# Moving the best-expert sweep, the mixing products and the row norms within the steps of a fused attention and routing kernel

## The diff under test

The eight operations that find the best expert (argmax) move on VectorE from the second quarter of a step to the first, and their scratch columns from bank 1 to banks 0 and 1. The row statistics move from the second quarter to the third. Head 4's mixing product moves from VectorE's fourth quarter to ScalarE's second; ScalarE's heads 5 and 6 then come in the third quarter and head 7 in the fourth, behind the exponential. ScalarE's row norms (`norm`) run in the second and third quarter in place of the third and fourth, and the turning of the normed rows comes ahead of that of the context on TensorE and ScalarE. GpSimd's split of the bias columns waits for two semaphores of their own, given by the copies of these columns, in place of those given behind the copies of the values.

```diff
 # GpSimd
-                    after(b_va, g + 1)
-                    after(b_vv, g + 1)
+                    after(b_cfa, g + 1)
+                    after(b_cfv, g + 1)
                     after(b_cbtr, g)
                     nc.gpsimd.tensor_copy(cb3[:, 0], cbf[:, :, 0:H]).then_inc(b_cbs, 1)
...
 # ScalarE
-                    if t in (2, 3) and runs(0):
-                        norm(u, par % 2, (2 * t - 4, 2 * t - 3))
+                    if t == 2 and runs(0):
+                        norm(u, par % 2, (2, 3))
                     if runs(S2):
                         n = (u - S2) * T + t
                         need(act, b_sub, n + 1)
...
-                        nc.scalar.activation(cbf[:, 0:2, :], src[:, :, D:VX], ACT.Copy)
+                        nc.scalar.activation(cbf[:, 0:2, :], src[:, :, D:VX], ACT.Copy).then_inc(b_cfa, 1)
...
-                    if t in (1, 2) and runs(S1):
-                        for h in ((5, 6), (7,))[t - 1]:
+                    if t > 0 and runs(S1):
+                        for h in ((4,), (5, 6), (7,))[t - 1]:
                             ins = nc.scalar.activation(kmix[:, k1, h, :], kt[:, k1, :], ACT.Copy, scale=mix_sb[:, h:h + 1])
-                        if t == 2:
+                        if t == 3:
                             ins.then_inc(b_kma, 1)
+                    if t == 1 and runs(0):
+                        norm(u, par % 2, (0, 1))
+                    if t == 3 and runs(0):
+                        norm_turned(u, par % 2)
                     if t == 3 and runs(S3):
                         need(act, c_tr, g3 + 1)
                         need(act, c_wd, g3)
                         nc.scalar.activation(ctxt[:, :], bank[2][:, :], ACT.Copy).then_inc(c_ct, 1)
-                    if t == 3 and runs(0):
-                        norm_turned(u, par % 2)
...
 # TensorE: the prefix sums of the routing, where no context of this step stands ahead
                             need(pe, b_cn, T * NG)
+                            need(pe, c_z, ARGMAX * (g5 + 1))
                             need(pe, c_rt, ROUTE * (g5 - 1) + 4)
...
+                    if t == 3 and runs(0):
+                        need(pe, b_va, g1 + 1)
+                        turn_norm(g0, k0)
                     if t == 3 and runs(S3):
                         need(pe, b_cn, T * g3 + T)
...
-                    if t == 3 and runs(0):
-                        need(pe, b_va, g1 + 1)
-                        turn_norm(g0, k0)
...
 # VectorE
-                        if t == 3 and runs(S1):
-                            mix(4, last=True)
                         dve.wait_ge(b_mx, n + 1)
...
-                    elif t == 3 and runs(S1):
-                        mix(4, last=True)
...
-                        v_.tensor_copy(cbf[:, 2:4, :], src[:, :, D:VX])
+                        v_.tensor_copy(cbf[:, 2:4, :], src[:, :, D:VX]).then_inc(b_cfv, 1)
...
                         for h in (1, 2, 3):
-                            mix(h, last=False)
+                            mix(h, last=h == 3)
...
-                    if t == 1:
-                        chosen(1)
+                    if t == 0:
+                        chosen(1, 2)
                     if t == 2:
                         routed(1)
                     if t == 3:
                         routed(5)
                     if runs(s):
                         v_.reciprocal(rden[:, tt % 2, :, :], cp[:, :, :, DH]).then_inc(b_rd, 1)
-                    if t == 1:
-                        chosen(2)
+                    if t == 0:
+                        chosen(3, 4, 5, 6, 7, 8)
+                    if t == 2:
+                        routed(2, 3)
                         row_stats(0)
-                        chosen(3)
+                        routed(4)
                         row_stats(2)
-                        chosen(4, 5, 6, 7, 8)
-                    if t == 2:
-                        routed(2, 3, 4)
```

More of the change, by code:

```diff
@@ L207, in build @@
         b_q = sem("b_q"); b_qt = sem("b_qt"); b_k = sem("b_k"); b_kt = sem("b_kt")
-        b_kmv = sem("b_kmv"); b_kma = sem("b_kma"); b_v = sem("b_v"); b_va = sem("b_va"); b_vv = sem("b_vv")
+        b_kmv = sem("b_kmv"); b_kma = sem("b_kma"); b_cfa = sem("b_cfa"); b_cfv = sem("b_cfv"); b_v = sem("b_v"); b_va = sem("b_va"); b_vv = sem("b_vv")
         b_sc = sem("b_sc"); b_mx = sem("b_mx"); b_sub = sem("b_sub"); b_exp = sem("b_exp"); b_ptr = sem("b_ptr")
@@ L1043, in _ @@
             at = [bank[0][:, c0 + i * T * E:c0 + (i + 1) * T * E].rearrange("p (t e) -> p t e", t=T) for i in range(2)]
[L1044 to L1047, removed]
+            c1 = c0 + 2 * T * E
+            c2 = c1 + T * (E + 1)
+            zc = bank[0][:, c1:c2].rearrange("p (t e) -> p t e", t=T)
+            zm = bank[0][:, c2:c2 + T * E].rearrange("p (t e) -> p t e", t=T)
+            r4 = [bank[i // 2][:, c2 + T * E + i % 2 * T:c2 + T * E + (i % 2 + 1) * T] for i in range(4)]
             def argmax(g, kr, n):
```

## The computation

```python
def tok(x):                       # 8 heads of width 16, d = 128
    h = (x - mean) * rsqrt(var + 1e-6) * ln_gamma + ln_beta
    return gelu(h.reshape(B, S // 4, 4 * E) @ W + b)

def attn(x, Wq, Wk, Wv, Wb, mixing, Wd, bd):
    q, k, v = x @ Wq.T, x @ Wk.T, heads(x @ Wv.T)
    scores = einsum('bld,hd,bsd->bhls', q, mixing, k)
    cb = einsum('bsd,hd->bhs', x, Wb)
    probs = softmax((scores + cb[:, :, None, :]) / sqrt(d / h))
    return (probs @ v) @ Wd.T + bd

def ffn(x):                       # idx1: the best expert, gate1: its share
    probs = softmax(x @ w_gating)
    idx1, gate1 = argmax(probs), max(probs) / (max(probs) + second(probs) + 1e-9)
    y = gelu(layernorm(x) * gamma @ w1[idx1]) @ w2[idx1]
    return gate1 * y

h = tok(x)
h = h + attn(layernorm(h))
h = h + ffn(layernorm(h))
```

## The kernel as it stood

| | |
|---|---|
| time, median of 3 runs | 565.12 us (564.69 to 565.22) |
| profiled execution | 564.0 us, span 562.2 us |
| mean granted TensorE clock | 0.981 |
| busy: PE / DVE / ACT / POOL | 488.4 / 400.5 / 356.3 / 364.7 us |
| scores L840 | 256 matmuls, mean 630 ns |
| subtraction L1264 | 64 x, mean 688 ns |
| maximum L1259 | 64 x, mean 686 ns; idle before them 36.0 us, most of it for PE L843 |
| exponential L644 | 64 x, mean 627 ns; idle before them 41.0 us, for DVE L1264 |

### Profiler output for the unedited kernel

How to read it: one execution, slowest core, us unless ns; L and a number is a source line. 1 busy time by engine, 2 the same in 40 slices (tenths; PEclk the granted TensorE clock), 3 DMA queues, 4 the chain that set the end, 5 groups by cost and what they waited for, 6 DMA issues and landing times.

```text
span 562.2 us, 15528 instructions
## 1 busy us (share of the span) xinstructions
PE 488.4 (87%) x4183; PEld 373.1 (66%) x4184; DVE 400.5 (71%) x1400; ACT 356.3 (63%) x777; POOL 364.7 (65%) x606
## 2 busy tenths in 40 slices
PE   2779999987899999988997889987869999999992
PEld 1679899963445555545554455554559999999991
DVE  6867888724689888889887888889866555555550
ACT  1669999976777676677664767665456455454450
POOL 5747878824444477877776777777576765565662
PEclk9989999997999999999999999999999999999997
DMA  8547666800000000000000000000556322222220
GB/s 318 152 114 178 173 174 187 234 1 1 2 0 3 1 18 14 17 16 21 22 11 11 20 19 15 14 21 11 130 173 184 105 72 67 68 71 61 69 62 6
DMA packets 32636, 39.91 MB, mean 71 GB/s; under 512 B 5296, under 2 KB 19250, under 8 KB 32578
## 3 DMA queue, kind: packets, MB, share of 16 engines
q1 hardware_dynamic: 27648, 30.43, 19.7%
q0 software_dynamic: 4256, 8.53, 4.5%
q10 hardware_dynamic: 674, 0.27, 0.2%
HBM read 29.88 MB, written 9.66 MB: 70 GB/s over the span
## 4 chain that ended last, share of the span: by engine, by line
PE 56%; DVE 19%; issue 10%; ACT 6%; POOL 5%; DMA 1%; SPq 0%; DVEq 0%; POOLq 0%; ACTq 0%
PE bank L807 11%; PE bank L795 11%; PE bank L720 6%; PE bank L840 5%; DVE xs L1230 3%; PE bank L733 3%; POOL rs L416 3%; DVE mx L1259 3%; PE bank L857 3%; PE bank L911 3%; PE bank L898 3%; PE bank L868 3%; PE bank L912 2%; PE bank L822 2%; PE bank L783 2%
## 5 line engine op out<-in xcount | busy, mean ns | idle before, releaser
L436 POOL DMA_INDIRECT rows<-row,pos x64 | 67.6, 1056 | 28.9 <-issue 22.9
L534 POOL DMA_INDIRECT out<-eo_b,er_b x53 | 56.9, 1074 | 41.6 <-DVE eo_b L1201 25.0
L840 PE MATMUL bank<-xs,qt 128*64 128x512 f32 x256 | 70.5, 630 | 6.0 <-DVE xs L1230 5.6
L807 PE MATMUL bank<-w_sb,xs 128*128 x552 | 73.3, 276 | 2.7 <-DVE xn_area L1201 2.3
L720 PE MATMUL bank<-tok_area 128*128 128x128 f32 x512 | 70.5, 282 | 0.0
L1259 DVE TENSOR_REDUCE mx<-bank 128x8 f32<-128x512 f32 x64 | 43.9, 686 | 36.0 <-PE bank L843 32.9
L807 PEld LDWEIGHTS bank<-w_sb,xs 128*128 128x128 f32 x552 | 67.2, 192 | 3.4 <-issue 3.2
L720 PEld LDWEIGHTS bank<-tok_area 128*128 128x128 f32 x512 | 65.3, 196 | 1.5
L644 ACT ACTIVATE pe_<-pr 128x512 f32<-128x512 f32 x64 | 40.1, 627 | 41.0 <-DVE pr L1264 40.7
L636 ACT ACTIVATE pt<-bank 128x512 f32<-128x512 f32 x64 | 38.0, 594 | 43.6 <-PE bank L868 43.3
L1007 DVE BATCH_NORM_STATS2 st<-xs 128x6 f32<-128x128 f32 x256 | 55.0, 278 | 14.6 <-POOL nm L418 9.8
(11 more groups left out here) (192 smaller groups left out, 1047.9 us busy)
## 6 DMA issues: line engine op xcount, KB each, us to landing
xs<-in_x SPq DMA_DIRECT2D x64, 256.0 KB, 2.8
tok_out<-in_w SPq DMA_DIRECT2D x16, 256.0 KB, 2.8
er_b<-rows SPq DMA_DIRECT2D x53, 66.0 KB
w_sb<-in_w SPq DMA_DIRECT2D x12, 256.0 KB, 5.3
tok_area<-rows SPq DMA_DIRECT2D x16, 66.0 KB, 2.3
rows<-row,pos POOLq DMA_INDIRECT x64, 2.5
out<-eo_b,er_b POOLq DMA_INDIRECT x53, 2.4
rows<-pad SPq DMA_DIRECT2D x12, 66.0 KB
```

The source lines that it names most:

```text
L436: nc.gpsimd.indirect_dma_start(out=rows[:, :], out_offset=bass.IndirectOffsetOnAxis(ap=pos[:, k, t:t + 1], axis=0), in_=row[:, k, t, 0:ROW ...
L534: nc.gpsimd.indirect_dma_start(out=out, out_offset=bass.IndirectOffsetOnAxis(ap=r[:, TOKEN:TOKEN + 1].bitcast(I32), axis=0), in_=o, in_off ...
L807: ins = mm(dst[:, 0:D], hidt[:, on.k(3), c, :], w2_sb[:, bass.ds(e2, 1), c, :], start=(c == 0), stop=(c == HC - 1))
L840: mm(sc[s * SEQ:(s + 1) * SEQ, :], qt[:, k, c:c + SEQ], kmix[:, k, :, c:c + SEQ], start=True, stop=False, skip_group_check=True)
```

## Forecast, written ahead of the run

An attention step of about 17.3 us was taken as a loop of all engines, with ScalarE now ending the path; 0.3 us a step over eleven full steps, 3.3 us, gave 561.8 us, range 555.5 to 569.5.

## On the chip

The kernel needs nearly the same time, 0.3% more.

The kernel after the change takes 566.17 us (median of 20 runs) against 564.7 us (20 runs) beside it: 1.003 times the time before, with a 95% interval of 1.0017 to 1.0043. It is slower by about 0.3%. The profiled execution took 566.85 us with a span of 564.9 us (before: 564.0 and 562.2 us).

A forecast was written before the change was run, and what follows sets the result against it.

The forecast's parts named there:

- the full steps: Attention steps of about 17.3 us: last exponential about 2 us sooner, next scores and transposes earlier, gain 0.3 us a step.
- the eleven steps that the prediction counted: All full steps of the attention part, each gaining 0.3 us, together 3.3 us.
- the early steps: Steps before the first best-expert sweep: claimed to gain nothing.
- The prediction's own strongest rival: Last exponential not 2 us sooner, product behind holds scores 0.65 us in some 14 steps: about 573 us; slower given 0.31.
- the row norms: Row norms a quarter sooner, with earlier bias columns: claimed to shorten only waits that ScalarE's path hides; no gain counted.
- ScalarE's path: End of a full step: ScalarE's mixing products and last exponential, claimed to end the path, that exponential starting near 317.3 us.
- head 4's product: Mixing product leaving VectorE ahead of the last softmax subtraction: claimed to free 0.89 us with its overlap.

## Looking back

### Why the prediction was wrong

**The main cause.** The change brought no gain, 566.17 us against 564.7 us, because head 7's mixing product was put behind the last exponential of a step, where the next step's scores wait for it. TensorE's idle time ahead of the scores rose from 6.0 to 21.6 us, 19.9 us of it for ScalarE's mixing products. With the product moved ahead of the exponential and nothing else changed the kernel took 555.0 us, 1.7% less than before the change. So the rest of the change is worth about 10 us, and the place of one operation spent all of it. What then makes the last 1.5 us, waits or a lower clock, stays open (below).

**What held: the full steps.** The prediction said that a full step gains 0.3 us: the last exponential comes 2 us sooner, the product behind it eats most of that. Steps are counted 1 to 16 by their copies of the keys. Measured from that copy, in one full step, before the change the last exponential starts 13.52 us into the step, the scores 13.02 us and the transposes of that exponential 14.25 us; after it 11.28, 12.72 and 13.94 us. The exponential came 2.24 us sooner, the scores 0.30 and the transposes 0.31 us. But of the eleven steps that the prediction counted, at 3.3 us together, only those from the ninth on gained: without the step in which the loop turns back, six of them gave 1.2 us.

**What failed: the early steps.** The prediction said that the steps before the first best-expert sweep (the eight operations that find the best expert) gain nothing, and priced them at zero. They lose. Nothing comes off VectorE there but one product, and in step 2 the last exponential started at 146.66 us instead of 146.44, no sooner, and the product behind it held the scores until 148.00 instead of 147.24. With the product ahead of the exponential in steps 1 to 4 alone the kernel took 563.5 us, 2.7 us less than after. In an execution of it at full clock the three steps from 2 to 5 show what the product's place was worth, 0.5, 0.9 and 0.5 us (in the first by the start of the scores, 10.54 against 11.07 us into the step); the rest of the 2.7 us may be the clock, granted 0.975 there in the median and 0.971 after. The next four steps, which already have the sweep and were counted as gains, lost 1.3 us together. In the first of them the exponential came 1.40 us sooner, not 2.24. Head 4's product, which left VectorE, had taken only 0.58 to 0.89 us in these four, against 1.20 us in most steps from the ninth on; that this is the reason was not tested.

The prediction's own strongest rival, that the exponential comes no sooner and the product behind it holds the scores, was the mechanism. It was priced for all steps or none (its sum, 14 steps at 0.65 us, gives 574 us, not 573), and it acted in some: in the full steps the earlier exponential made up for it, in the early ones nothing did.

**A part that was not foreseen: the clock.** In the profiled execution TensorE fell to half its clock (granted 0.50) for some 10 us in the step from 2 to 3; that step took 19.27 us instead of 14.72. The fall, at 146.6 us, came ahead of that step's wait for head 7's product, which began at 146.83 us, so this wait did not bring it on. Two kernels with head 7 ahead of the exponential there, the same order of work in that step, took, in one execution each, 17.80 us with such a stretch of some 7 us and 14.97 us without. So a stretch of 7 us is worth about 2.8 us, and the order of work alone does not decide whether it comes. In the kernel after, the longer one is worth an estimated 3.8 us: 19.27 less 14.97, less 0.5 us for the product's place.

The profiled executions before and after differ by 2.7 us, and the parts are these, in us:

| part | after less before |
|---|---|
| product's place, steps 2 to 5 | +1.9 |
| lower clock, step 2 (estimate) | +3.8 |
| steps 5 to 9 | +1.3 |
| six full steps from 9 on | -1.2 |
| the step in which the loop turns back | -2.5 |
| behind step 16 | -0.7 |

The clock alone is larger than the difference. The mean granted clock of the 20 executions after is 0.971 in the median, that of 19 executions of the kernel before, run beside the experiments, 0.978. The one execution after that had 0.979 was the fastest, 562.92 us, which is below the median before. One execution proves little, but it says that the 1.5 us between the medians may well be the clock's.

**A part priced at nothing: the row norms.** The prediction let the row norms a quarter sooner and the earlier bias columns hide behind ScalarE's path. Two kernels that differ only in these (and the order in which normed rows and context are turned), both with head 4's product on VectorE beside the mask product, took 566.6 us with them and 564.4 us without. There they cost about 2 us; what they do beside the other parts was not run.

**A term that was mis-read: head 4's product.** The prediction took 0.89 us for it from one step and put that down to overlap. The operation takes 0.48 us by itself; in most steps from the ninth on it took 1.20 us, because it ran beside GpSimd's mask product of 1.9 us and ended 0.29 us after it. This hold also decides what the sweep is worth. The sweep alone (the best-expert operations moved to the first quarter, the row statistics to the third) left the time where it was (564.4 us, ratio 0.9995): head 4's product then started 1.1 us sooner, took 2.42 us and ended as late as ever. With that product moved ahead as well, out from beside the mask product, the kernel took 558.1 us, 1.2% less. So the sweep frees time that only counts once head 4's product has left that place, as it does when it goes to ScalarE. That move by itself, with head 7 behind the exponential and without the sweep, cost 5.6% (596.5 us, at a mean granted clock of 0.942).

The Trainium skill, SBUF — State Buffer, section Who interferes with whom, states that a VectorE `tensor_scalar` in a two-port mode and a GpSimd instruction share a pair of ports that the one which issues first holds for its whole instruction while the other blocks, and that `tensor_reduce` does not contend on this chip. The trace agrees on the hold: the product (`TENSOR_SCALAR`) took up to 2.42 us beside the mask product and 0.48 us elsewhere, while the maximum (`TENSOR_REDUCE`) beside it kept its 0.68 us. It agrees on the order only in part. Five products in three kernels, whose records start 0.11 to 0.21 us ahead of the mask product's, kept their 0.48 us, and the mask product took 2.02 to 2.13 us instead of 1.9; but with the sweep alone the product's record also starts about 0.2 us ahead in most steps, and there it was the one held. No row shows the mode. One of the five, before the change:

```profile
144.56 0.48 DVE L1230 TENSOR_SCALAR xs<-kt,cols 128x512 f32<-128x512 f32 x1
144.67 2.13 POOL L487 TENSOR_TENSOR cbm<-cbt,head_bf 96x1024 bf16<-96x1024 bf16 x1 [1.89 <-ACT cbt L673]
```

**A gain by chance.** Before the change the step in which the loop turns back took 19.98 us, since VectorE's first maximum came 2.81 us late with nothing in the profile to wait for:

```profile
303.55 0.69 DVE L1259 TENSOR_REDUCE mx<-bank 128x8 f32<-128x512 f32 x1 [2.81 <-issue]
```

After it that step took 17.45 us: VectorE idles 2.68 us there for the scores anyway.

```profile
307.58 0.69 DVE L1263 TENSOR_REDUCE mx<-bank 128x8 f32<-128x512 f32 x1 [2.68 <-PE bank L845]
```

The 2.5 us are in the result and were not in the prediction; no run was made for them.

### What to carry to other kernels

When work is moved between engines, look at the last operation that the next stage waits for, and at what it now stands behind in its own queue: 0.7 us of work behind an operation that itself comes late cost 2% here against the same work ahead of it. Price a move in every kind of step, those where the pipeline fills too, since what pays for it in the full steps may be missing there. An operation that takes longer in one place than the same operation elsewhere may be held by another: find what it ends with before its time is counted as saved or movable. And when a wait and a lower clock meet, look which came first before one is called the cause of the other.

### What the runs showed of the hardware

- A VectorE product from SBUF to SBUF (128x512, f32) takes 0.48 us. Beside a GpSimd product of 1.9 us over SBUF it took 0.58 to 2.42 us where it was held, and it then ended about 0.3 us after GpSimd's, whether it had started early or late. In five other places it kept its 0.48 us and GpSimd's took 2.02 to 2.13 us. The starts of the records do not tell which of the two is held: VectorE's was ahead by 0.11 to 0.21 us in these five, and by about 0.2 us in the kernel with the sweep alone, where VectorE was held.
- TensorE's granted clock fell to 0.50 in step 2, 1.7 us after a wait of 1.41 us had ended, and one stretch of some 7 us at this level cost about 2.8 us. With head 7's product ahead of the exponential, the same order of work in that step and a wait of 1.41 or 1.42 us, it fell in one execution and stayed at 1.00 in another.
- At the turn of the loop VectorE's first operation came 2.81 us late before the change, with nothing in the profile to wait for.
